# Second layer of a two-layer model: time mixing and router in one loop, mixes folded into doubled weights

**Profile.** How to read it: one execution, slowest core, us unless ns; L and a number is a source line. 1 busy time by engine, 2 the same in 40 slices (tenths; PEclk the granted TensorE clock), 3 DMA queues, 4 the chain that set the end, 5 groups by cost and what they waited for, 6 DMA issues and landing times. The chain is left out here.

```text
span 2436.5 us, 29745 instructions
## 1 busy us (share of the span) xinstructions
PE 1672.2 (69%) x10214; PEld 970.2 (40%) x10214; DVE 1559.1 (64%) x3345; ACT 1295.1 (53%) x1183; POOL 392.9 (16%) x385
## 2 busy tenths in 40 slices
PE   4578888888797979766346676766774666556555
PEld 4323333333333434221245555655652333333355
DVE  2737474747475656521476767667634999999774
ACT  0099999999999999998121122211212222222032
POOL 0123231313131313211111101111010111111000
PEclk9799999999999989998667666666676888777766
DMA  3200000000000000000200000000000000000040
GB/s 123 86 1 1 1 1 2 1 2 1 2 1 2 1 2 1 1 1 1 67 1 1 6 7 7 7 6 1 7 1 18 0 0 0 0 0 0 0 138 1
DMA packets 30740, 30.49 MB, mean 13 GB/s; under 512 B 2516, under 2 KB 29824, under 8 KB 30592
## 3 DMA queue, kind: packets, MB, share of 16 engines
q1 hardware_dynamic: 30592, 28.57, 3.9%
HBM read 20.08 MB, written 8.49 MB: 12 GB/s over the span
## 5 line engine op out<-in xcount | busy, mean ns | idle before, releaser
L375 ACT ACTIVATE a_TP<-SC 128x2048 f32<-128x2048 f32 x288 | 564.9, 1961 | 115.2 <-PE SC L481 115.1
L381 ACT ACTIVATE a_TP<-a_TP 128x2048 f32<-128x2048 f32 x288 | 576.2, 2002 | 0.0
L503 PE MATMUL OB<-a_TP,a_VA 128*17 128x512 f32 (+3 forms) x3072 | 324.9, 520 | 4.2 <-POOL a_TP L350 4.2
L350 POOL TENSOR_SCALAR_AFFINE_SELECT a_TP<-a_TP 128x512 f32<-128x512 f32 x256 | 190.2, 761 | 715.1 <-ACT a_TP L381 715.1
L481 PE MATMUL SC<-a_QT,a_KT 64*128 64x512 f16 (+3 forms) x1536 | 184.7, 342 | 173.1 <-ACT a_TP L375 171.3
L481 PEld LDWEIGHTS SC<-a_QT,a_KT 64*128 64x128 f16 x1536 | 53.3, 96 | 399.4 <-ACT a_TP L375 371.1
L1411 PE MATMUL t_BK<-t_XK,t_WT 128*128 128x512 f32 x128 | 75.6, 756 | 107.5 <-DVE t_XK L1514 107.5
L432 PE MATMUL AUX<-a_WQKV,a_HT 128*128 128x512 f32 x256 | 125.2, 615 | 4.9 <-DVE a_VR L669 3.8
L700 DVE COPY a_OS<-OB 128x512 f32<-128x512 f32 x64 | 44.0, 687 | 124.5 <-PE OB L503 123.6
L967 POOL TENSOR_TENSOR r_H<-r_H,r_ROWS 128x2048 f32<-128x2048 f32 x8 | 36.0, 4504 | 504.8 <-PE r_BK L994 504.8
L503 PEld LDWEIGHTS OB<-a_TP,a_VA 128*17 128x17 f32 x3072 | 62.0, 98 | 137.4 <-issue 106.7
(11 more groups left out here) (291 smaller groups left out, 3417.1 us busy)
## 6 DMA issues: line engine op xcount, KB each, us to landing
X<-in_L_attn_x_dram SPq DMA_DIRECT2D x8, 1024.0 KB, 5.4
out_dram<-X SPq DMA_DIRECT2D x1, 8192.0 KB, 26.2
wmod<-in_L_wmod_dram SPq DMA_DIRECT2D x2, 1536.0 KB, 7.9
r_ROWS<-mod_dram SPq DMA_DIRECT2D x8, 384.0 KB, 6.4
r_N<-in_L_ffn_W_dram SPq DMA_DIRECT2D x2, 640.0 KB
r_NQ<-in_L_ffn_W_qkv_dram SPq DMA_DIRECT2D x1, 768.0 KB
r_N<-in_L_ffn_W_dram SPq DMA_DIRECT2D x1, 682.0 KB
a_Z<-in_L_attn_w_q_dram SPq DMA_DIRECT2D x1, 256.0 KB, 2.8
```

The lines of the kernel that those rows point to most:

```text
L350: last_mask = nc.gpsimd.affine_select(out=t, in_=t, compare_op=ALU.is_ge, fill=0.0, base=0, pattern=[[0, 4], [1, P]], channel_multiplier=-1)
L375: nc.scalar.activation(TP[:, u % NTP], SC[:], ACT.Tanh, scale=1.0 / (50.0 * DK ** 0.5 * SPLIT_SCALE ** 2)).then_inc(s_th, 1)
L381: nc.scalar.activation(t, t, ACT.Exp, scale=50.0).then_inc(s_ex, 1)
L503: last = nc.tensor.matmul(OB[m % 2][32 * j:32 * j + DK + 1, to:to + n], VA[:, i, 4 * q + j, :], TP[:, u % NTP, j, at:at + n], start=(i == ...
```

**Old kernel.**

- profiled execution, its own time: 2438.72 us (span 2436.5 us)
- busy: TensorE / VectorE / ScalarE / GpSimd: 1672.2 / 1559.1 / 1295.1 / 392.9 us
- VectorE reciprocals L1547: 104.6 us, 16 of 6540 ns
- GpSimd differences L1379: 48.0 us, 16 of 3019 ns
- output store from X, 8192 KB: 26.2 us to landing

**Computes.**

```python
h = layernorm(x) * (1 + ca) + sa
xx = pad(h, ((0, 0), (1, 0), (0, 0)))[:, :-1]          # the token before
xk = h * time_mix_k + xx * (1 - time_mix_k)            # xv, xr alike
k, v, sr = xk @ Wk.T, xv @ Wv.T, sigmoid(xr @ Wr.T)
# scan over tokens: out = (eu*ek*v + a) / (eu*ek + b); a = ew*a + ek*v; b = ew*b + ek   (ek = exp(k))
x = x + ga * ((sr * out) @ Wo.T)

h = layernorm(x) * (1 + cb) + sb
probs = softmax(h @ gate_w.T)                          # 8 experts
top2_w, top2_idx = top_k(probs, 2)
keep = (counts_of(top2_idx) <= 2560)                   # an expert over capacity is dropped whole
x = x + gb * sum over kept experts of comb * (relu(h @ W1 + b1) @ W2 + b2)
```

**Patch.** The two functions become one, `time_mixing_and_experts`. The mix of neighbouring tokens moves from the data into the weights: with WM[0] = mix * W and WM[1] = (1 - mix) * W each projection is the product of WM[0] with HT plus that of WM[1] with HT shifted by one token, so it has twice the matmuls. The reciprocal becomes an approximate root and a square on ScalarE (the seed) and one Newton step on VectorE. The residual x is added by TensorE, as a product with the identity into the same PSUM bank, and ScalarE copies the new x out, from where it is stored batch by batch. The router's product is taken in the same loop from the transposed new x with centred, scaled gate weights; the inverse deviation and the shift are applied once behind the loop. The weights are loaded and transposed in the block itself.

Core of the diff (blank lines are left out; the set-up of constants, the loads and the branch for kept experts as well):

```diff
-def staggered(eng, front, back, early=()):
+def staggered(eng, front, back, early=(), begun=False):
@@ -761,8 +761,9 @@
             elif which == 2 and not first:
                 step(1 - slot, b - 1)
-    for _, step in early:
-        step(0, 0)
+    if not begun:
+        for _, step in early:
+            step(0, 0)
     beside(0, 0, first=True)
     with eng.Fori(0, B // 2 - 1) as j:
         beside(1, 2 * j + 1)
@@ -1320,7 +1321,11 @@
                           [(.75, mean)])
...
+        SA_ = [sb(f"SA{s}", [P, 2, T + 1]) for s in S2]
+        SB_ = [sb(f"SB{s}", [P, 2, T + 1]) for s in S2]
+        TH = [Z[s][:].rearrange("p (h i) c -> p h (i c)", h=2) for s in S2]
+        WN = EKV[1][:].rearrange("p h t -> p (h t)")[:, 0:6 * D].rearrange("p (m o c) -> p m o c", m=3, o=2)
+        REC = [SB_[s][:, :, 1:T + 1] for s in S2]
+        XN = [EKV[s][:].rearrange("p h (i c) -> p (h i) c", c=D) for s in S2]
...
+                with sp.Fori(0, B // 2) as j:
+                    for n in S2:
+                        sp.wait_ge(s["x_new"], 2 * j + n + 1)
+                        sp.dma_start(xo[:, bass.ds((2 * j + n) * NT, NT), :], XN[n]).then_inc(s["stored%d" % n], 16)
...
+                def project(m, name, before):
+                    def half(o):
+                        def step(n, b):
+                            if before:
+                                pe.wait_ge(s[before], 2 * b + o + 1)
+                            else:
+                                pe.wait_ge(s["h"], b + 1)
+                            for c in range(2):
+                                for v in range(2):
+                                    for h in range(2):
+                                        last = nc.tensor.matmul(BK[n][2 * o + c][:, :], WM[v][:, m, h, o * P:(o + 1) * P],
+                                                                HT[n][:, h, 1 - v + c * 512:1 - v + (c + 1) * 512],
+                                                                start=(v == h == 0), stop=(v == h == 1))
+                            last.then_inc(s[name], 1)
+                        return step
+                    return half
...
+                def project_out(n, b):
+                    pe.wait_ge(s["y"], b + 1)
+                    for i in range(NT):
+                        bank = BK[n][i // 2][:, (i % 2) * D:(i % 2 + 1) * D]
+                        xt = X[:, bass.ds(b * NT + i, 1), :].rearrange("p a c -> p (a c)")
+                        nc.tensor.matmul(bank, ident[:], xt, start=True, stop=False)
+                        for h in range(2):
+                            last = nc.tensor.matmul(bank, EK[n][:, h, i * P:(i + 1) * P], WOG[n][:, h, :],
+                                                    start=False, stop=(h == 1))
+                        if i % 2:
+                            last.then_inc(s["projected"], 1)
+                def x_t(n, b):
+                    pe.wait_ge(s["x_new"], b + 1)
+                    for h in range(2):
+                        for i in range(NT):
+                            last = nc.tensor.transpose(BK[n][2 * h + i // 4][:, (i % 4) * P:(i % 4 + 1) * P],
+                                                       XN[n][:, i, h * P:(h + 1) * P], ident[:])
+                    last.then_inc(s["xT"], 1)
                 def logits(n, b):
-                    pe.wait_ge(s["h"], b + 1)
+                    pe.wait_ge(s["xT_out"], b + 1)
                     for i in range(NT):
                         for h in range(2):
-                            last = nc.tensor.matmul(BK[n][0][:, i * NE:(i + 1) * NE], HT[n][:, h, i * P:(i + 1) * P],
-                                                    GW[:, h, :], start=(h == 0), stop=(h == 1))
+                            gc = GC[:, h, bass.ds(b, 1), :].rearrange("p b e -> p (b e)")
+                            last = nc.tensor.matmul(BK[n][3][:, i * NE:(i + 1) * NE], HT[n][:, h, 1 + i * P:1 + (i + 1) * P],
+                                                    gc, start=(h == 0), stop=(h == 1))
                     last.then_inc(s["logits"], 1)
...
+                k, v, r = project(0, "k", None), project(1, "v", "exp_k"), project(2, "r", "exp_kv")
+                staggered(pe, [(.1, k(0)), (.2, k(1)), (.3, v(0)), (.4, v(1)), (.6, r(0)), (.7, r(1))],
+                          [(.5, project_out), (.8, x_t), (.85, logits)],
+                          [(.9, wo_t), (.95, lambda n, b: z_t(n, b, s))], begun=True)
...
+                def root(n, b):
+                    act.wait_ge(s["denominator"], b + 1)
+                    nc.scalar.activation(REC[n], EK[n][:], ACT.Abs_reciprocal_sqrt).then_inc(s["root"], 1)
+                def seed(n, b):
+                    act.wait_ge(s["root"], b + 1)
+                    nc.scalar.activation(REC[n], REC[n], ACT.Square).then_inc(s["seed"], 1)
+                def x_out(n, b):
+                    act.wait_ge(s["y"], b + 1)
+                    for m in range(4):
+                        act.wait_ge(s["projected"], 4 * b + m + 1)
+                        last = nc.scalar.activation(XN[n][:, 2 * m:2 * m + 2, :], BK[n][m][:, :].rearrange("p (a b) -> p a b", a=2),
+                                                    ACT.Copy)
+                    last.then_inc(s["x_new"], 1)
+                def x_t_out(n, b):
+                    act.wait_ge(s["xT"], b + 1)
+                    for h in range(2):
+                        for c in range(2):
+                            last = nc.scalar.activation(HT[n][:, h, 1 + c * 512:1 + (c + 1) * 512], BK[n][2 * h + c][:, :],
+                                                        ACT.Copy)
+                    last.then_inc(s["xT_out"], 1)
...
+                for v, mix in ((0, COL[:, 3, :]), (1, OMC[:, 1, :])):
+                    for hh in range(2):
+                        nc.scalar.activation(WM[v][:, 1, hh, :], BK[1][1][:, hh * D:(hh + 1) * D], ACT.Identity,
+                                             scale=mix[:, hh:hh + 1]).then_inc(s["weights_mixed"], 1)
+                wo_out(0, 0)
+                h(0, 0)
+                exp_k, tanh_r = unary(EK, ACT.Exp, 1.0, "k", "exp_k"), unary(TH, ACT.Tanh, 0.5, "r", "tanh_r")
+                staggered(act, [(.1, exp_k(0)), (.2, exp_k(1)), (.5, tanh_r(0)), (.55, tanh_r(1)), (.7, root), (.75, seed)],
+                          [(.45, x_out), (.6, x_t_out)],
+                          [(.3, z), (.4, scale_wo), (.8, wo_out), (.9, h)], begun=True)
...
+                for m in (0, 2):
+                    for v, mix in ((0, COL[:, 2 + m, :]), (1, OMC[:, m, :])):
+                        for h in range(2):
+                            nc.vector.tensor_scalar(WM[v][:, m, h, :], BK[1][m][:, h * D:(h + 1) * D], mix[:, h:h + 1], None,
+                                                    ALU.mult).then_inc(s["weights_mixed"], 1)
...
+                def gated(n, b):
+                    dve.wait_ge(s["tanh_r"], 2 * b + 2)
+                    dve.wait_ge(s["numerator"], b + 1)
+                    nc.vector.scalar_tensor_tensor(out=EKV[n][:], in0=TH[n], scalar=1.0, in1=EKV[n][:], op0=ALU.add,
+                                                   op1=ALU.mult).then_inc(s["gated"], 1)
+                def error(n, b):
+                    dve.wait_ge(s["seed"], b + 1)
+                    nc.vector.tensor_tensor(EK[n][:], EK[n][:], REC[n], ALU.mult).then_inc(s["error"], 1)
+                def refined(n, b):
+                    dve.wait_ge(s["error"], b + 1)
+                    nc.vector.scalar_tensor_tensor(out=REC[n], in0=EK[n][:], scalar=-2.0, in1=REC[n], op0=ALU.add,
+                                                   op1=ALU.mult).then_inc(s["refined"], 1)
+                def y(n, b):
+                    dve.wait_ge(s["refined"], b + 1)
+                    dve.wait_ge(s["gated"], b + 1)
+                    nc.vector.tensor_tensor(EK[n][:], REC[n], EKV[n][:], ALU.mult).then_inc(s["y"], 1)
...
+                def stats2(n, b):
+                    dve.wait_ge(s["x_new"], b + 1)
+                    for i in range(NT):
+                        last = nc.vector.bn_stats(ST2[n][:, i, :], XN[n][:, i, :])
+                    last.then_inc(s["stats2_in"], 1)
+                    wait_apart(dve, s["stats2_in"], b + 1)
+                    for i in range(NT):
+                        last = nc.vector.bn_aggr(MV2[n][:, i, :], ST2[n][:, i, :])
+                    last.then_inc(s["stats2_mid"], 1)
+                    wait_apart(dve, s["stats2_mid"], b + 1)
+                    nc.vector.tensor_scalar(RS[0][:, bass.ds(b * NT, NT)], MV2[n][:, :, 1], 1e-5, None,
+                                            ALU.add).then_inc(s["stats2"], 1)
+                    dve.wait_ge(s["stats2"], b + 1)
+                staggered(dve, [(.2, exp_kv(0)), (.25, exp_kv(1)), (.5, scan(0, SB_, EK, "scanned_b")),
+                                (.52, scan(1, SB_, EK, "scanned_b")), (.55, with_bonus(SB_, EK, "denominator", "scanned_b")),
```

(217 more changed lines are left out.)

294 lines of the change are left out of this document (50 added, 244 removed).

**After the run.** The edit cost 2.0% of the run time.

The kernel became slower: median 2487.1 us (2486.03 to 2487.91, four runs) against 2437.97 us on the same chip, ratio 1.0203 with a 95% interval of 1.0186 to 1.0221. That is 49 us more, clear of the spread of the runs, which is 2 us in one kernel and 5 in the other; 70 us more were forecast.

A forecast was written before the change was run, and what follows sets the result against it. TensorE was to take over from VectorE as the limit: about 74.5 us per batch against 66, 68 us over eight batches, with about 10 us saved at the start and given back in the drain; 2508 us, range 2465 to 2545.

The forecast's parts named there:

- VectorE stops being the limit: Time mixing: mixes, reciprocals, residual add and GpSimd contention leave VectorE, leaving about 37 us per batch on it.
- Three doubled projections: Key, value and r projections on TensorE: 7.03 us each without double weights, twice that, three times, 42.2 us per batch.
- TensorE's sum of 65 us without waits: TensorE per batch: projections 42.2, output projection 11.1, two transpose sets up to 3.65 each, router 4.3, Wo under 1 us.
- Waits of 3.3 us for each of two evictions: Serial end of a batch: each eviction keeps TensorE waiting 2.79 us and some tenths, counted as 3.3 us twice.
- 2 us for ScalarE's root and seed: Before Wo's eviction: root and seed, about 2 us each, covered only by the router products; some 2 us stay.
- 1 us of low clock: Key projection after short idles: lower clock, 9.52 instead of 7.03 us seen after one, counted as 1 us per batch.
- The sum: Per batch 65 + 3.3 + 3.3 + 2 + 1, about 74.5 us against 66; over eight batches 68 us more.
- The two terms around the batches: Around the eight batches: start without the weights' own block saves about 10 us; last drain gives about as much back.
- The way to the other side: TensorE at full clock with evictions hidden: 60 to 63 us per batch, near 2420 us; chance of faster 0.04.

**Why the prediction was right.**

The prediction was slower, 2508 us with a range of 2465 to 2545; measured were 2487.1 us against 2437.97. The direction and the mechanism held, and the size of the loss was taken 21 us too large.

The main cause: folding the mix of neighbouring tokens into the weights doubles the fp32 projections, 24 more matmuls per batch, and so makes TensorE the engine that sets the pace. With the shifted half of every projection left out the kernel took 2319.13 us, 168 us less. With the mix put back on GpSimd and VectorE, and all else of the change kept, it took 2372.17 us: the doubling costs 115 us net, and the rest of the change gains 67 us on the 2439.53 us of the kernel before on that chip. The measured loss is the difference of the two.

Point by point:

- VectorE stops being the limit. Right: 37 us per batch were forecast and 34.90 measured, where it had 52.06 of 55 us before. Freeing it this far is more than could be used. The run with the mix back on it has 42.96 us there, in a batch of 57.47, and is the fastest of the runs that compute everything.
- Three doubled projections cost 42.2 us of TensorE per batch. Right: 29.31 + 13.75 = 43.1 us, 1.8 of which (29.31 less twice 13.75) are the low clock at the start of the keys. The prediction had read 2.5 us for such a start, behind an idle of 13.98 us that it called short, and priced it with 1; here the idle was 3.04 us.
- TensorE's sum of 65 us without waits. Right as a sum (65.82), but partly by luck, since its parts were off both ways: the transposes of the new x took 1.91 and not 3.65 us, since they follow the r projection at full clock (granted 1.00); the output projection 10.3 and not 11.1; the router products 5.93 and not 4.3, since the clock falls to 0.50 while they run. At full clock, in the run with another order, they took 3.63 us.
- Waits of 3.3 us for each of two evictions, 2 us for ScalarE's root and seed ahead of Wo's eviction, and 1 us of low clock, 9.6 us in all. This is the mis-sized term: the trace shows 2.24 us for the copy of the new x (ScalarE copied in 2.07 us, where the 2.79 us of the eviction of h had been taken), 3.04 for h and 0.77 for Wo, 6 us. The low clock costs more than the 1 us, but its cost already stands in the busy time. Root and seed took the 2 us each that were forecast, and a table load of 1.28 us before them, yet nothing of them was left over: the slow router products covered all three, and ScalarE then stood idle for 1.97 us until Wo was transposed. The 0.77 us are Wo's eviction itself.
- The sum. A batch took 71.86 us instead of 74.5, and 2.6 us over eight batches are the 21 us. The two terms around the batches came out nearly as forecast: the start saved 12 us and not 10, and what is left over for the last batch's drain is 14 us (61.3 us more behind the first key projection, less eight times 5.9) and not 10. The cost of a batch before was rounded down in the sum (55 + 11.6 is 66.6, and 66 was used), which is worth 5 us.
- The way to the other side was that TensorE stays at full clock and the evictions hide, near 2420 us. It did not happen as the loop stands. Moving the transposes of x before the second half of the r projection, and root and seed behind h's eviction, took 41 us off, to 2446.1 us, with the doubled weights: at 1.0026 (1.0014 to 1.0037) of the kernel before it is still not faster. So the end of a batch is a real second cost, but hiding a part of it does not make the doubling pay.
- That TensorE's sum sets the time was also tested with a small item: adding the residual on VectorE instead of TensorE took 3.6 us off TensorE and 3.6 us off the batch (71.86 to 68.25 us), 28 us in all. The residual in PSUM is thus the change's second misplaced item.

Not tried: the mix on the data, the residual on VectorE and the new order together, so whether their gains add up stays open. Nor was the rest of the change taken apart: which part of it (the one loop, the root in place of the reciprocal, the early start) gains how much of the 67 us is not shown.

**What to carry to other kernels.**

Before moving work from a limiting engine to one that waits, add up what the other will have to do per iteration: here 34.7 us of TensorE became 65.8 (with the router's part now in the loop) while 52.1 us of VectorE became 34.9, so the limit moved past its old place. Removing elementwise work by doubling fp32 matmuls was dear here: 24 matmuls of 0.88 us, 21 us of TensorE, replaced about 8 us of VectorE and 6 us of waiting per batch. When several changes come in one, run the kernel with each one taken back: here one of them hid a gain of 67 us.

**What the runs showed of the hardware that was not expected.**

ScalarE loads a function table twice per batch in the new loop, 1.28 us each, once before the approximate root and once before the exponentials; the second layer before the change shows none. The load before the root lies in the serial end of a batch. The next activation starts 0.01 us after the load, and the one before it had ended 0.02 us ahead. The Trainium skill, "ScalarE: Activation LUTs", section "What ACT_TABLE_LOAD costs", gives about 1283 ns for the load, with which the trace agrees, and a drain of about 1380 ns beside it, for which these 0.01 and 0.02 us leave no room.

TensorE's clock fell twice per batch. The changed kernel's stretches from the router products through the transposes of z into the keys of the next batch (length; busy time of TensorE, of its weight loads, of VectorE, ScalarE and GpSimd, with instruction counts; granted clock; DMA share and rate; the granted clock is the third figure from the end):

```profile
2121.60:2127.40 5.80, 5.80 (x33) 5.80 (x33) 0.00 (x0) 4.98 (x3) 0.00 (x0) 0.60 0.00 0
...
2129.24:2132.95 3.71, 3.68 (x16) 3.28 (x16) 3.67 (x9) 0.00 (x0) 0.00 (x0) 0.50 0.00 0
...
2134.00:2135.00 1.00, 0.00 (x0) 0.00 (x0) 0.97 (x2) 1.00 (x2) 0.00 (x0) 1.00 0.00 0
...
2136.00:2137.00 1.00, 1.00 (x2) 0.59 (x3) 1.00 (x2) 1.00 (x1) 0.00 (x0) 0.72 0.00 0
2137.00:2138.00 1.00, 1.00 (x2) 0.34 (x1) 1.00 (x1) 0.20 (x1) 0.00 (x0) 0.50 0.00 0
...
2140.00:2142.00 2.00, 2.00 (x6) 0.85 (x5) 1.97 (x2) 0.00 (x0) 0.00 (x0) 1.00 0.00 0
```

Over the router products the clock has a mean of 0.60, and in the transposes of z it is 0.50, the lower of its two levels (1.2 GHz), though TensorE is busy in these stretches for 5.80 of 5.80 and 3.68 of 3.71 us. While TensorE waits for h it is back at 1.00, where it helps nobody; it falls again as the keys begin and is at full speed (2.4 GHz) from 2140 us. A TensorE that the page calls busy can thus run at half clock, and here the keys lost 1.8 us to it behind the wait of 3.04 us. The same router products (16 of them, 32 records) took 3.63 us at a granted clock of 1.00 when they followed a half of the r projection without a wait; the wait for h that came later in that run passed at 0.50, and the keys again began at 0.50. What sets the moment at which the clock changes, these rows do not show. The Trainium skill, "TensorE: Matmul & The Clock Gate", section "What's actually happening", says that "the default state is throttled, and activity releases the throttle"; the rows of the keys, 0.50 at first and 1.00 after some us of work, agree, while the row of the wait, 1.00 with TensorE idle, is not explained by this sentence alone.
